# Routed experts: the last expert's even block counts in tiles of two blocks

## What was changed

For the last expert the number of tiles is 64 b // 128, half the block count, instead of (43 b + 86) // 128, so that an even count has narrow tiles alone and an odd one has one wide tile. The word that carries an expert's tile numbers gets a wider field for the count of narrow tiles, and three engines run the last expert's narrow tiles after the first in a loop. The other experts' tiles stay as they are.

```diff
+            first = nc.s_assert_within(word // 2048, 0, TMAX - 1, skip_runtime_bounds_check_because=why)
+            after = nc.s_assert_within(word % 2048 // 64 + word % 2, 1, TMAX, skip_runtime_bounds_check_because=why)
+            narrow = nc.s_assert_within(word % 64 // 4, 0, 2 if e < E - 1 else MBLK // 2,
+                                        skip_runtime_bounds_check_because=why)
...
+                if e < E - 1:
+                    with pool.If(narrow // 2):
+                        tile(second(t0), e, 2)
+                    rest = pool.snap(t0 + 1 + narrow // 2, max_val=TMAX)
+                else:
+                    rest = pool.snap(nc.s_assert_within(t0 + narrow + (narrow == 0), 1, TMAX, skip_runtime_bounds_check_because="the last expert's narrow tiles come first"))
+                    with pool.If(narrow > 1):
+                        with pool.Fori(second(t0), rest) as t:
+                            tile(t, e, 2)
                 with pool.If(rest < t1):
                     with pool.Fori(rest, t1) as t:
                         tile(t, e, WIDE)
...
-            meanwhile(dve.tensor_scalar(parts_i[:, 0, :], parts_i[:, 2, :], 43.0, 86.0, ALU.mult, ALU.add), 5)
+            dve.tensor_scalar(parts_i[:, 0, 0:E - 1], parts_i[:, 2, 0:E - 1], 43.0, 86.0, ALU.mult, ALU.add
+                              ).then_inc(dve_step, 1)
+            steps[0] += 1
+            meanwhile(dve.tensor_scalar(parts_i[:, 0, E - 1:], parts_i[:, 2, E - 1:], 64.0, 0.0, ALU.mult, ALU.add), 5)
```

More of the change, by code:

```diff
@@ L345, in expert_bounds @@
             why = "VectorE counts at most TMAX tiles, and at most two narrow ones in an expert"
-            first = nc.s_assert_within(word // 1024, 0, TMAX - 1, skip_runtime_bounds_check_because=why)
-            after = nc.s_assert_within(word % 1024 // 32 + word % 2, 1, TMAX, skip_runtime_bounds_check_because=why)
-            narrow = nc.s_assert_within(word % 32 // 8, 0, 2, skip_runtime_bounds_check_because=why)
+            first = nc.s_assert_within(word // 2048, 0, TMAX - 1, skip_runtime_bounds_check_because=why)
+            after = nc.s_assert_within(word % 2048 // 64 + word % 2, 1, TMAX, skip_runtime_bounds_check_because=why)
+            narrow = nc.s_assert_within(word % 64 // 4, 0, 2 if e < E - 1 else MBLK // 2,
+                                        skip_runtime_bounds_check_because=why)
             return first, after, narrow
@@ L355, in second @@
             return nc.s_assert_within(first + 1, 1, TMAX - 1, skip_runtime_bounds_check_because="a tile follows it")
-        WORD_MAX = 1056 * TMAX + 31
+        WORD_MAX = (2048 + 64) * TMAX + 63
         PIECES = [[j] for j in range(HJ - 2)] + [[], [HJ - 2, HJ - 1]]
@@ L452, in _ @@
             pool.memset(parts[:, :, :], 0.0).then_inc(consts_made, 1)
-            pool.memset(bounds[:, E:], 32).then_inc(consts_made, 1)
+            pool.memset(bounds[:, E:], 64).then_inc(consts_made, 1)
             pool.affine_select(out=own[:, :], in_=own[:, :], compare_op=ALU.is_ge, fill=0.0, base=0,
@@ L618, in _ @@
                     tile(t0, e, WIDE)
-                with pool.If(narrow // 2):
-                    tile(second(t0), e, 2)
-                rest = pool.snap(t0 + 1 + narrow // 2, max_val=TMAX)
+                if e < E - 1:
[7 more added lines that the diff above has]
+                            tile(t, e, 2)
                 with pool.If(rest < t1):
@@ L898, in _ @@
                     tile(t0, e, WIDE, True)
-                with act.If(narrow // 2):
-                    tile(second(t0), e, 2, False)
-                rest = act.snap(t0 + 1 + narrow // 2, max_val=TMAX)
+                if e < E - 1:
+                    with act.If(narrow // 2):
+                        tile(second(t0), e, 2, False)
+                    rest = act.snap(t0 + 1 + narrow // 2, max_val=TMAX)
+                else:
+                    rest = act.snap(nc.s_assert_within(t0 + narrow + (narrow == 0), 1, TMAX, skip_runtime_bounds_check_because="the last expert's narrow tiles come first"))
+                    with act.If(narrow > 1):
+                        with act.Fori(second(t0), rest) as t:
+                            tile(t, e, 2, False)
                 with act.If(rest < t1):
@@ L1216, in _ @@
             dve.wait_ge(dve_step, steps[0])
-            dve.tensor_scalar(trims[:, :], half_i[:, :], 0.0, -31.0, ALU.is_equal, ALU.mult).then_inc(dve_step, 1)
-            dve.scalar_tensor_tensor(word[:, :], word[:, :], 4.0, parts[0:1, 1, 1:E + 1], ALU.mult, ALU.add
+            dve.tensor_scalar(trims[:, :], half_i[:, :], 0.0, -63.0, ALU.is_equal, ALU.mult).then_inc(dve_step, 1)
+            dve.scalar_tensor_tensor(word[:, :], word[:, :], 16.0, parts[0:1, 1, 1:E + 1], ALU.mult, ALU.add
                                      ).then_inc(dve_step, 1)
@@ L1232, in _ @@
             then(dve.scalar_tensor_tensor(empty[:, :, :], table, 0.0, spare_row[:, :, :], ALU.is_equal, ALU.mult))
-            dve.scalar_tensor_tensor(bounds[:, 0:E], word[:, :], 8.0, steer[:, :], ALU.mult, ALU.add
+            dve.scalar_tensor_tensor(bounds[:, 0:E], word[:, :], 4.0, steer[:, :], ALU.mult, ALU.add
                                      ).then_inc(bounds_ready, 1)
@@ L1322, in _ @@
                     _, next_t1, next_narrow = expert_bounds(dve, e + 1)
-                with dve.If(narrow // 2):
-                    tile(second(t0), e, 2, False, e)
-                rest = dve.snap(t0 + 1 + narrow // 2, max_val=TMAX)
+                if e < E - 1:
+                    with dve.If(narrow // 2):
+                        tile(second(t0), e, 2, False, e)
+                    rest = dve.snap(t0 + 1 + narrow // 2, max_val=TMAX)
+                else:
+                    rest = dve.snap(nc.s_assert_within(t0 + narrow + (narrow == 0), 1, TMAX, skip_runtime_bounds_check_because="the last expert's narrow tiles come first"))
+                    with dve.If(narrow > 1):
+                        with dve.Fori(second(t0), rest) as t:
+                            tile(t, e, 2, False, e)
                 with dve.If(rest < t1):
@@ L1712, in keep_bounds @@
             def keep_bounds(word, n):
-                first, short, narrow = word // 1024, word % 1024 // 32, word % 32 // 8
+                first, short, narrow = word // 2048, word % 2048 // 64, word % 64 // 4
                 pe.reg_mov(first_tile[n], first)
```

## The computation

```python
x = x + conv_attention(layernorm_over_channels(x))       # (2, 256, 32, 32)
t = to_tokens(x)                                         # 2048 tokens of 256
xt = layernorm(t)
gate = softmax(xt @ Wg)                                  # 8 experts
topv, topi = top_k(gate, 2); topv = topv / (sum(topv) + 1e-6)
for e in range(8):
    h = gelu(xt @ W1[e] + b1[e])                         # 256 -> 1024, exact gelu
    y = h @ W2[e] + b2[e]                                # 1024 -> 256
    out = out + y * score[:, e]                          # score is 0 unless e was chosen
t = t + out
```

## The kernel as it stood

| | before |
|---|---|
| time, median of 3 runs | 391.78 us (390.69 to 393.12) |
| the profiled execution: time, span | 395.59 us, 393.8 us |
| PE busy | 358.5 us (91%) |
| DVE / ACT / POOL busy | 248.2 / 243.4 / 168.8 us |
| the chain that ended last: PE / DVE / ACT / issue / POOL | 77% / 8% / 6% / 4% / 2% |
| output transfers of GpSimd (line 608) | 36, mean 1852 ns |

### Profiler output for the unedited kernel

One profiled execution on the slowest core, in us unless ns is written; L12 is line 12 of the kernel. 1 busy time (PEld: TensorE's weight loads), 2 busy tenths in 40 slices (PEclk: granted clock), 3 DMA queues, 4 the chain that ended last, 5 costly groups with the idle time before them and its releaser, 6 DMA issues.

```text
span 393.8 us, 8094 instructions
## 1 busy us (share of the span) xinstructions
PE 358.5 (91%) x2352; PEld 322.7 (82%) x2353; DVE 248.2 (63%) x612; ACT 243.4 (62%) x503; POOL 168.8 (43%) x212
## 2 busy tenths in 40 slices
PE   5989979999999978899999999999999999999910
PEld 4434557788788977899999999999999999999910
DVE  5948468788686699684537546786378747735310
ACT  2486556668756687486538566886478766755400
POOL 5800000001104464725535554763667755754560
PEclk8699998999999886899999999999999999999975
DMA  7910000000003179366422373366823841432351
GB/s 257 290 44 0 2 1 2 0 0 2 0 2 108 46 279 321 99 218 204 109 38 46 56 229 78 42 165 162 250 53 61 232 89 42 56 56 42 40 67 15
DMA packets 22539, 37.45 MB, mean 95 GB/s; under 512 B 2432, under 2 KB 17152, under 8 KB 22368
## 3 DMA queue, kind: packets, MB, share of 16 engines
q1 hardware_dynamic: 14896, 25.41, 19.3%
q0 software_dynamic: 7600, 11.61, 16.9%
HBM read 27.64 MB, written 9.37 MB: 94 GB/s over the span
## 4 chain that ended last, share of the span: by engine, by line
PE 77%; DVE 8%; ACT 6%; issue 4%; POOL 2%; DVEq 0%; ACTq 0%; POOLq 0%
PE banks L1337 11%; PE banks L1339 11%; PE banks L1338 11%; PE banks L1693 8%; PE banks L1695 8%; PE banks L1697 8%; PE banks L1375 5%; PE banks L1452 4%; PE banks L1566 2%; PE banks L1636 2%; PE banks L1370 2%; ACT prob L713 2%; POOL out_rows L608 1%; PE banks L1522 1%; PE banks L1358 1%
## 5 line engine op out<-in xcount | busy, mean ns | idle before, releaser
L856 ACT ACTIVATE h_raw<-banks,b1t 128x384 f32<-128x384 f32 (+1 forms) x112 | 61.8, 552 | 69.6 <-PE banks L1339 69.6
L1275 DVE TENSOR_TENSOR h_lo<-h_raw,h_hi 128x384 fp32r<-128x384 f32 (+1 forms) x112 | 55.8, 501 | 66.2 <-ACT h_hi L859 65.3
L608 POOL DMA_INDIRECT out_rows<-y_out,idx_out x36 | 66.7, 1852 | 40.9 <-DVE y_out L1266 31.6
L1693 PE MATMUL banks<-w_hi,h_hi 128*128 128x256 f32 x288 | 82.9, 288 | 0.5 <-DVE h_lo L1275 0.2
L1697 PE MATMUL banks<-w_hi,h_lo 128*128 128x256 f32 x288 | 81.3, 282 | 0.0
L1695 PE MATMUL banks<-w_lo,h_hi 128*128 128x256 f32 x288 | 81.3, 282 | 0.0
L1337 PE MATMUL banks<-x_hi,w_hi 128*128 128x256 f32 (+2 forms) x224 | 69.5, 310 | 1.2 <-DVE x_lo L1305 1.1
L1339 PE MATMUL banks<-x_hi,w_lo 128*128 128x256 f32 (+2 forms) x224 | 68.8, 307 | 0.0
L1338 PE MATMUL banks<-x_lo,w_hi 128*128 128x256 f32 (+2 forms) x224 | 68.8, 307 | 0.0
L859 ACT ACTIVATE h_hi<-banks,b1t 128x384 fp32r<-128x384 f32 (+1 forms) x112 | 61.8, 551 | 0.0
L1693 PEld LDWEIGHTS banks<-w_hi,h_hi 128*128 128x128 f32 x288 | 54.8, 190 | 1.5 <-DVE h_lo L1275 1.1
(11 more groups left out here) (220 smaller groups left out, 660.9 us busy)
## 6 DMA issues: line engine op xcount, KB each, us to landing
w_raw<-in_w SPq DMA_DIRECT2D x16, 1024.0 KB, 8.0
xn_rows<-xn SPq DMA_DIRECT2D x2, 1056.0 KB, 4.7
x<-in_x_tok SPq DMA_DIRECT2D x4, 512.0 KB, 6.0
out_rows<-x SPq DMA_DIRECT2D x1, 2048.0 KB, 9.3
b2b<-in_b SPq DMA_DIRECT2D x1, 1024.0 KB, 4.7
xg<-xn_rows,idx_in POOLq DMA_INDIRECT x45, 3.0
out_rows<-y_out,idx_out POOLq DMA_INDIRECT x36, 4.3
out_rows<-x POOLq DMA_DIRECT2D x1, 384.0 KB, 3.4
```

The lines of the kernel that those rows point to most:

```text
L608: pool.indirect_dma_start(out_d, bass.IndirectOffsetOnAxis(ap=idx_out[:, i:i + 1], axis=0), y_out[:, i, :], None, compute_op=ALU.add).then ...
L856: act.activation(h_raw[j % RING][:, 0:w], banks[:, j % RING, 0:w], ACT.Gelu, bias=bias)
L1275: dve.tensor_tensor(h_lo[:, j, 0:w], h_raw[j % RING][:, 0:w], h_hi[:, j, 0:w].bitcast(F32), ALU.subtract).then_inc(h_split, 1)
L1693: pe.matmul(out, h_hi[:, j, r], w_hi[e % 2][:, c], start=j == 0 and i < 2, stop=False, skip_group_check=True)
```

## A guess before measuring

TensorE was taken to bound the experts, with only the last tile's tail behind it. TensorE +0.5, one transfer less -1.9 and routing +0.1 summed to -1.3 us, or 390.5 us, range 388.9 to 392.4.

## On the chip

Faster: a run takes 0.6% less time than it did.

The changed kernel takes 389.58 us (median of 15 runs, 387.94 to 391.37) against 391.78 us (15 runs): a ratio of 0.994, 95% interval 0.9916 to 0.9964, or 1.4 to 3.3 us less.

A forecast was written before the change was run, and what follows sets the result against it.

The forecast's parts named there:

- TensorE: Last expert: three narrow tiles (about 11.9 us each) replace two wide ones (35.2 us together), costing 0.3 to 0.7 us more.
- one output transfer less: Tail after TensorE ends: two transfers in place of three, starting 1.93 us apart, so the end comes 1.9 us sooner.
- the routing: Routing: one more small VectorE operation costs 0.1 to 0.2 us, entered in the sum as +0.1.
- the closing of the program: After the last tile's transfers: some 9.5 us of landing and closing until the span ends, with no change entered.
- The start of the last transfers: Tail: the later gather makes the index copy, not the scaling, release transfers at about the old distance; 0.6 us gets no credit.
- Six blocks in the last expert: Two wide tiles after the last weight split taken as the last expert's six blocks; with three blocks, nothing changes.
- Slower by way of GpSimd: Last expert: GpSimd's 11 us overflows 12 us, or loops stall; 1.5 us more per tile, 395 us; over 1% slower: 0.03.

The follow-up runs named there:

- straight-line form: Changed kernel with the last expert's three narrow tiles written one behind the other on VectorE, ScalarE and GpSimd, no condition or loop there: 389.14 us, 0.9924 of the kernel before.
- With 86 transfers: Changed kernel with three narrow tiles in a row, the last gathering two of three blocks for the tile that never comes: 390.45 us, 0.9963 of the kernel before.

## Looking back

### Why the prediction came out right, and where its reasons were wrong

The forecast was 390.5 us, 1.3 us less than before, within 388.9 to 392.4; measured were 389.58, 2.2 us less. The direction and the range held. The sum behind them was +0.5 us for TensorE, -1.9 for one output transfer less, +0.1 for the routing, and nothing else. Two of its sizes and one assumption failed.

**The main cause of the gain is the closing of the program, which the prediction took as fixed.** It counted "some 9.5 us of landing and closing" behind the last transfer and never asked whether the change touches them. From the last transfer's start to the span's end the kernel before took 11.05 us and the changed one 8.18, since GpSimd's final drain, a single instruction that runs once the transfers have landed, fell from 6.86 to 3.87 us. From the last expert's first matmul to the last transfer's start the changed kernel was 0.85 us slower. A third tile brings three gathers more (GpSimd gathers three blocks for each tile, whatever its width), and these shorten the drain. With three narrow tiles, written one behind the other, but no gather in the last one the drain was 6.86 us again; with the old two wide tiles and three unneeded gathers added in the last expert it was 3.92, and from that expert's first matmul to the end it took 50.43 us, against 53.12 before and 51.10 with the change. The same three gathers added early, in the second expert, gave 5.96. What GpSimd does in the drain stays open.

**One output transfer less: right in size.** It was to save 1.9 us. Transfers at the end of the two kernels start 1.92 to 1.95 us apart. Leaving one out of the old kernel's tail made the time from the last expert's first matmul to the end 1.89 us shorter; adding one to the changed kernel's made it 1.79 us longer. Neither moved the drain by more than 0.1 us. But what the change saved by it was spent again by the next two points.

**TensorE: right in sign, mis-sized.** Three narrow tiles in place of two wide ones were to cost 0.3 to 0.7 us, at 11.9 us a tile. They cost 1.31 us (36.55 in place of 35.24): from first matmul to first matmul the tiles took 12.40 and 12.04 us, and the last one 12.11. The price isn't what its row shows: the narrow tile there, from 177.20 to 189.40 us in the trace before, took 12.20 us, all of it busy, and three of these are 1.4 us more than two wide ones. By the starts of the matmuls, layer 1 (144 of 256 columns in place of 96 of 384) took 17.70 us in place of 16.84, layer 2 17.79 in place of 17.48, and turning the rows 1.06 in place of 0.93. Of the first tile's excess 0.24 us is a wait for VectorE, whose first split came late behind the bias sum of the tile before and register work for the new expert. Without conditions and loops the three tiles took 36.70 to 36.94 us, so the new loops aren't what the rest went to.

**The routing: too small to be read.** One more VectorE operation was to cost 0.1 us. It takes 0.14 us itself, but from the block count to the first gather the profiled executions of the two kernels and their nine variants took 4.97 to 5.32 us, with that operation or without.

**The start of the last transfers: "at about the old distance" was wrong.** It was argued that the shorter bias sum and scaling bring nothing, since the gather for a tile that never comes would hold the index copy that releases the transfers. That gather did end later, 1.97 us behind TensorE's end in place of 0.55. But the first transfer started 4.45 us behind TensorE's end, in place of 2.96: the bias sum was 0.33 us shorter, but VectorE waited 0.71 us more before the scaling, in branch and register instructions of the new conditions; the scaling, which was to lose a block, kept its three and took 0.18 us more; and GpSimd paused 0.92 us longer before the transfer. The scaling, not the copy, was the last to be ready. With the three tiles written one behind the other, without conditions and loops, the scaling came 0.7 us sooner, and the pause then held the transfers. Only without the gather did they start early, the first one 2.5 us behind TensorE's end, and the longer drain took that back. So the gather does delay the transfers, as argued; that the pause does more of it than the copy is read from these two kernels and isn't tested by itself.

**Six blocks in the last expert** was a guess that the rows couldn't settle; the changed kernel's 256-column matmuls settled it.

**Slower by way of GpSimd** (about 11 us of work, too much for a narrow tile of 12 us) didn't come about: in the second narrow tile GpSimd took 10.3 us from the index copy of its gather (347.72 us) to the end of its last copy of scores (358.04), and then waited 0.72 us for TensorE.

That the forecast came near is luck: it rests on two errors of opposite sign. Up to the last transfer's start it had +0.5 and -1.9, so -1.4 us, where +0.85 was measured: 2.3 us too low. And it had nothing for the closing, where -2.9 was measured.

### What to carry to other kernels

Read the end of a program as a stage of its own: from the last transfer's start to the span's end, in both traces, before a gain is put down to the work ahead of it. Where GpSimd issues many indirect transfers, that closing can differ by 3 us between kernels whose computation is the same, so a kernel that merely issues another number of gathers, or issues them later, may look better or worse for that reason alone. The narrower last tile saved its transfer, 1.9 us, and the change gave more than that back: 1.3 us on TensorE and 1.5 us by a later start of the first transfer.

### What the runs showed of the hardware

- GpSimd's final drain took the same time to the nanosecond in several different kernels: 6.855 us with 84, 83 and 84 indirect transfers (two wide tiles, the same with one transfer less, three narrow tiles without the last gather), 3.874 us in the changed kernel and in its straight-line form, and 5.957 us with three early gathers, whether the tiles were wide or narrow. It isn't chance, and it isn't the landing of the data, which comes ahead of it (in the changed kernel the last landing was signalled at 383.48 us and the drain began at 383.75).
- In the changed kernel, its straight-line form and the one with a transfer more, GpSimd started the first transfer of the tail 1.80 us behind its last wait; with 83 or 84 transfers in the program it was 0.75 to 0.88. With three early gathers it was 0.86 (wide tiles) and 1.17 (narrow), with six 1.42. With 86 transfers, or with three late gathers in the kernel before, the pause is missing too (0.87 and 0.85), and the drain is short all the same, so the pause is not the price of the short drain.
- GpSimd's transfers of one kind are not all alike. In the kernel before, an output transfer of the tail took 1.6 us, but the 32nd, 49th and 65th indirect transfer of the program, output transfers too, took 3.1 us each. They take 3.1 in the changed kernel as well, and with three late gathers; with early gathers in the second expert the long ones come elsewhere (the 41st 3.4 us with wide tiles, and with six the 61st 5.4). Why, and whether the drain is the last of this series, no run tests.
- An indirect transfer's record ends well before its data has landed: the changed kernel's last one was recorded until 381.30 us, and GpSimd's wait for it let go at 383.5. The Trainium skill, Perfetto Trace Analysis, section "DMA Instruction — SWDGE (GPSIMD)", has it that such a record ends when the descriptors have been generated and not when the data has moved; the trace agrees that the data lands later, by 2.2 us here.
